# Two edge convolutions take five of sixteen tiles by matmul in place of four, a turn ahead, and GpSimd alone splits the edge attributes

## The chip, the cores and the metric

One core of a Trainium2 chip runs the whole program. The metric is the device time of one execution in microseconds. Engines are called as in the profile: PE (TensorE), DVE (VectorE), ACT (ScalarE), POOL (GpSimd), SP (SyncE, which issues DMAs).

## What is computed

A graph of 3125 nodes with 96 features and 53125 edges (self-loops among them, sorted by target) runs through four residual layers with LayerNorm. Cut to what matters:

```python
def _egnn_conv(x, src, dst, edge_attr, W_msg, W_edge, W_root, b):
    msg = x[src] @ W_msg + edge_attr @ W_edge          # 53125 x 96, edge_attr 53125 x 32
    agg = jax.ops.segment_max(msg, dst, num_segments=x.shape[0])
    agg = jnp.where(jnp.isneginf(agg), 0.0, agg)
    return agg + x @ W_root + b
...
x = _layernorm(x + L0(x))       # 2 hops of a normalised adjacency
x = _layernorm(x + L1(x, edge_attr))  # leaky_relu(conv), twice, with _egnn_conv
x = _layernorm(x + L2(x))       # 16 hops with teleport
x = _layernorm(x + L3(x))       # GCN, graph norm, relu, GCN
```

## The kernel before

The stages follow one another, each in a block of its own that ends when all engines are done with it. First the program builds a dense matrix of edge counts (25 tiles of 125 rows) in SBUF; the hops of L0, L2 and L3 are matmuls with it, 128 columns of counts stationary and 192 columns (a 16-bit high and low part of 96 features) moving.

Beside the two hops of L0, `AttrHalves` splits the edge attributes into a high and a low 16-bit half for the convolutions, in 34 chunks of 80 x 625, with two buffers for each of raw, hi and lo. SP loads a chunk (L643), ACT casts it to hi (L660, placed by L855 to L857 between ACT's steps of the hops), POOL subtracts for lo (L667), SP stores both halves (L650) and loads the chunk after next into the buffer. At the end of the stage SP waits for all stores and parks the state in ten DMAs (L797).

Each `edge_conv` runs 26 turns of 16 tiles of 128 edges, four groups of four. It needs the rows y[src], 192 columns of 16 bits each, y being x @ W_msg in halves. Twelve tiles, three groups, are gathered from memory by POOL with indirect DMAs (L1225), one a tile, into two buffers of a turn; the four gathers of a group wait until the same group of two turns before was used (L1223, `s_msg`). `messages` multiplies the gathered rows by an identity, which turns them and adds hi and lo (L1244, L1245), on top of edge_attr @ W_edge (L1234), in one of four PSUM banks. The last group is *taken*: y lies in SBUF in 25 tiles of 125 nodes; ACT offsets the 512 source indices by the lane (L1345), DVE compares them with each tile's place (L1294), which gives a one-hot of 125 x 512, and PE multiplies y's tile (stationary) by the one-hot (moving), hi and lo one after the other: 50 matmuls (L1256, L1257) that sum in one bank.

DVE then runs a running maximum along the edges of each group (`scan`, L1304) with a mask that restarts it at each target (loaded by SP, L1193; attributes L1191), PE turns the result back (L1265), ACT copies it (L1351) and stores it (L1353). After the convolution the last edge of each target is fetched (L1385).

The order of each engine is written by hand. A turn on PE is

```python
messages(i, 0); take(i, 0, 1); turn_back(i - 1, 3)
messages(i, 1); take(i, 2, 3); turn_back(i, 0)
messages(i, 2); take(i, 4, 5); turn_back(i, 1)
take(i, 6, 7); edges(i, GG, False); turn_back(i, 2)
```

where the numbers of a take are chunks of three (the last of four) of the 25 tiles. DVE has two chunks of one-hots after each scan; the 13 slots for one-hots let it run four chunks ahead.

Of the kernel before, what the change touches and what calls it, by code (L numbers as in the profile page):

```python
# [23 lines left out]
P = 125  # L24
# [37 lines left out]
FROM_POOL = 12  # L62
# [4 lines left out]
MSGS = 4  # L67
# [559 lines left out]
class AttrHalves:  # L627


    def __init__(self, c, st, tag):  # L630
        def sb(name, dt):
            return st.enter_context(c["nc"].sbuf_tensor(f"{tag}_{name}", [HP, 2, PREP], dt))

        self.raw, self.hi, self.lo = sb("raw", F32), sb("hi", F16), sb("lo", F16)
        self.s_raw, self.s_stored = ([c["sem"](f"{tag}_{n}{k}") for k in range(2)] for n in ("raw", "stored"))
        self.s_hi, self.s_lo = c["sem"](f"{tag}_hi"), c["sem"](f"{tag}_lo")
        self.done = 0
# [18 lines left out]
    def scalar(self, act, n):  # L656
        act.wait_ge(self.s_raw[n % 2], 16 * (n // 2) + 16)
        if n >= 2:
            act.wait_ge(self.s_stored[n % 2], 32 * (n // 2))
        act.copy(self.hi[:, n % 2, :], self.raw[:, n % 2, :]).then_inc(self.s_hi, 1)  # L660
# [97 lines left out]
def hops(c, tag, h, x0, keep, teleport, count, norm=None, bias=None, out=None, halves=None, later=False):  # L758
# [6 lines left out]
    with ExitStack() as st:  # L765
# [14 lines left out]
        with nc.Block() as block:  # L780
# [47 lines left out]
            def _(act):  # L828
# [8 lines left out]
                def one(hop, t, n, last_hop):  # L837
# [17 lines left out]
                    while halves and halves.done < NPREP and halves.done * (count * T - 10) <= (hop * T + t) * NPREP:  # L855
                        halves.scalar(act, halves.done)
                        halves.done += 1  # L857
# [270 lines left out]
def edge_conv(c, tag, w_edge, y, ends=False):  # L1128
# [4 lines left out]
    idx_all = c["idx_all"]  # L1133
    last_it = N_IT - 1
    LEFT = E - (EP - GW)
    GG = FROM_POOL // GT
    with ExitStack() as st:
        sem = st.enter_context(phase_semaphores(nc))

        def sb(name, shape, dt):  # L1140
            return st.enter_context(nc.sbuf_tensor(f"{tag}_{name}", shape, dt))
        gat = sb("gathered", [ET, 2, FROM_POOL, 2 * F], F16)
        scanned = sb("scanned", [F, 2, GW], F32)
        attr = sb("attr", [AE, GT, GW], F16)
        mk = sb("mask", [F, GT, GW], BF16)
# [3 lines left out]
        srcs = sb("srcs", [128, GW], F16)  # L1149
        off = sb("offset_srcs", [P, GW], F16)  # L1150
        hot = sb("hot", [P, RING, GW], F16)
        lane = sb("lane", [P, 1], F32)
        none = sb("none", [1, F], F32) if ends else None
        s_none = sem(f"{tag}_none")
        msg = st.enter_context(nc.psum_tensor(f"{tag}_msg", [128, MSGS, BANK], F32))
        taken = st.enter_context(nc.psum_tensor(f"{tag}_taken", [128, 2, BANK], F32))
        tr = st.enter_context(nc.psum_tensor(f"{tag}_tr", [128, 2, BANK], F32))
        s_w, s_wf, s_we, s_init, s_zero, s_msg, s_scan, s_tr, s_back, s_srcs, s_off, s_hot, s_took = (
            sem(f"{tag}_{n}") for n in ("w", "wf", "we", "init", "zero", "msg", "scan", "tr", "back", "srcs", "off", "hot", "took"))
        s_gat = [[sem(f"{tag}_gat{k}_{g}") for g in range(GG)] for k in range(2)]  # L1160
        s_ea, s_mk = ([sem(f"{tag}_{n}{g}") for g in range(GT)] for n in ("ea", "mk"))
# [4 lines left out]

        def bank_of(i, g):

            return (msg[0:F, (i * GG + g) % MSGS, :]) if g < GG else taken[0:F, i % 2, :]

        def scans_before(i, g):

            if g == GG:
                return (i - 2) * GT + g + 1
            m = i * GG + g - MSGS
            return m // GG * GT + m % GG + 1

        with nc.Block() as block:
            @block.sync
            def _(sp):  # L1180
# [6 lines left out]
                def load_group(i, g, width):  # L1187
                    n = i * GT + g
                    sp.wait_ge(s_msg, n + 1)
                    for q in (0, AE // 2):  # L1190
                        sp.dma_start(attr[q:q + AE // 2, g, 0:width], halves_v[:, n * GW:n * GW + width]).then_inc(s_ea[g], 16)  # L1191
                    sp.wait_ge(s_scan, n + 1)
                    sp.dma_start(mk[:, g, 0:width], c["mask_d"][:, n * GW:n * GW + width].to_broadcast([F, width])).then_inc(s_mk[g], 16)  # L1193
# [3 lines left out]
                load_srcs(0, GW)  # L1197
                load_srcs(1, GW)
                if ends:
                    sp.wait_ge(s_none, 1)  # L1200
                    sp.dma_start(c["scan_d"][EP:EP + 1, :], none[:, :]).then_inc(s_none, 16)
                for i in range(N_IT):
                    for g in range(GT):
                        load_group(i, g, LEFT if i == last_it and g == GT - 1 else GW)
                        if g == 2 and 0 < i < last_it:
                            load_srcs(i + 1, LEFT if i + 1 == last_it else GW)
                if ends:
                    sp.wait_ge(s_none, 17)

            @block.gpsimd  # L1210
            def _(pool):
# [7 lines left out]

                for i in range(N_IT):  # L1220
                    for g in range(GG):
                        if i >= 2:
                            pool.wait_ge(s_msg, (i - 1) * GT + g + 1)  # L1223
                        for j in range(g * GT, g * GT + GT):
# [6 lines left out]
            def _(pe):  # L1231
                def edges(i, g, start):
                    pe.wait_ge(s_ea[g], 32 * i + 32)
                    return pe.matmul(bank_of(i, g), we[:, :], attr[:, g, :], start=start, stop=not start)  # L1234

                def messages(i, g):
                    if scans_before(i, g) > 0:
                        pe.wait_ge(s_scan, GT + scans_before(i, g))
                    edges(i, g, True)
                    pe.wait_ge(s_gat[i % 2][g], 16 * GT * (i // 2 + 1))  # L1240
                    for j in range(GT):
                        to = bank_of(i, g)[:, j * ET:(j + 1) * ET]
                        row = gat[:, i % 2, g * GT + j, :]
# [4 lines left out]
                def take(i, *chunks):  # L1248

                    for h in chunks:  # L1250
                        if h == 0 and scans_before(i, GG) > 0:
                            pe.wait_ge(s_scan, GT + scans_before(i, GG))
                        pe.wait_ge(s_hot, i * NC + h + 1)
                        for k, t in enumerate(CHUNKS[h]):
                            one_hot = hot[:, SLOTS[h % len(SLOTS)] + k, :]
                            pe.matmul(bank_of(i, GG), y[:, t, 0:F], one_hot, start=(t == 0), stop=False)  # L1256
                            last = pe.matmul(bank_of(i, GG), y[:, t, F:2 * F], one_hot, start=False, stop=False)  # L1257
# [9 lines left out]

                pe.wait_ge(s_we, 2)
                for i in range(N_IT):
                    messages(i, 0)  # L1270
                    take(i, 0, 1)
# [14 lines left out]
            def _(v):  # L1286
                def one_hots(i, *chunks):

                    for h in chunks if i < N_IT else ():
                        v.wait_ge(s_off, i + 2)  # L1290
                        if i * NC + h >= len(SLOTS):
                            v.wait_ge(s_took, i * NC + h - len(SLOTS) + 1)
# [4 lines left out]
                def scan(i, g):  # L1297
                    n = i * GT + g
                    k = g % 2
                    v.wait_ge(s_mk[g], 16 * i + 16)  # L1300
# [3 lines left out]
                    v.tensor_tensor_scan(scanned[0:F, k, :], mk[:, g, :], bank_of(i, g),  # L1304
                                         scanned[0:F, 1 - k, GW - 1:GW], ALU.add, ALU.max).then_inc(s_scan, 1)

                if ends:
                    v.memset(none[:, :], 0.0).then_inc(s_none, 1)
# [12 lines left out]
                v.memset(scanned[0:F, 1, GW - 1:GW], 0.0).then_inc(s_zero, 1)  # L1321
                v.wait_ge(s_zero, 1)
                v.wait_ge(s_w, 64)
                v.tensor_scalar(wf[:, :], wf[:, :], YS, None, ALU.mult).then_inc(s_wf, 1)
                v.wait_ge(s_wf, 1)
                v.tensor_copy(we[:, :], wf[:, :]).then_inc(s_we, 1)
                v.wait_ge(s_we, 1)
                v.tensor_tensor(we[64:AE, :], wf[64:AE, :], we[64:AE, :], ALU.subtract).then_inc(s_we, 1)
                one_hots(0, 0, 1, 2, 3)
                for i in range(N_IT):  # L1330
                    scan(i, 0)
                    one_hots(i, 4, 5)
                    scan(i, 1)
                    one_hots(i, 6, 7)
                    scan(i, 2)
                    one_hots(i + 1, 0, 1)
                    scan(i, 3)
                    one_hots(i + 1, 2, 3)

            @block.scalar  # L1340
            def _(act):
                def offset_srcs(i):

                    act.wait_ge(s_srcs, 16 * i + 16)
                    act.activation(off[:, :], srcs[0:P, :], ACT.Identity, bias=lane[:, 0:1]).then_inc(s_off, 1)  # L1345

# [10 lines left out]
                offset_srcs(0)  # L1357
                for i in range(N_IT):
                    if i:
                        send_back(i - 1, 3)  # L1360
                    send_back(i, 0)
                    if i < last_it:
                        act.wait_ge(s_hot, (i + 1) * NC)
                        offset_srcs(i + 1)
                    send_back(i, 1)
# [107 lines left out]
```

## Time and profile before

| | us |
|---|---|
| three runs | 2385.97, 2387.95, 2390.21 |
| profiled execution | 2390.54 |
| its span | 2388.7 |
| mean granted clock of PE | 0.915 |

The profile shows one execution. Its page lists busy time by engine and the costliest groups of instructions; a row there gives line, engine, operation, tile written and tiles read, shape, count, then busy time and mean duration in ns, then the engine's idle time just before them with what ended it ("issue": nothing that the profile shows; "remote": an engine or transfer that it can't name). Timelines list an engine's instructions with their start in us from the start of the span. Stretches (windows) sum each engine's busy time in a part of the span. By the timelines the stages lie so: the counts until 121, L0's hops until 256, the first convolution from 279 to 783, the second from 840 to 1350, L2's hops from about 1410.

### The profile page before, as it was taken

To read this page: it belongs to the slowest core of one execution; us is meant where nothing else is said; L and a number is where in the kernel's file an instruction comes from. 1 tells how busy PE (TensorE), PEld (TensorE's weight loads), DVE (VectorE), ACT (ScalarE), POOL (GpSimd) and SP (SyncE) were. 2 spreads that over 40 slices of the span, in tenths; PEclk is the share of its full clock that TensorE was granted. 3 is DMA by queue.
4 is the path that set the end of the run, shared out by engine and by line. 5 is a ranking of instruction groups with operands and counts; after the bars stand their busy time and mean duration, and the time that the engine had idled before them with its cause. 6 is when DMAs were issued, how large, how long until landed. Compare 5 with 4: busy or idle time off the path is not lost. (4 is left out here: it accounts for less than half of the span.)

```text
span 2388.7 us, 46635 instructions
## 1 busy us (share of the span) xinstructions
PE 2004.2 (84%) x18497; PEld 1661.3 (70%) x18497; DVE 1181.5 (49%) x3480; ACT 622.6 (26%) x1791; POOL 811.8 (34%) x742
## 2 busy tenths in 40 slices
PE   4588568888889348888989469999999999999868
PEld 3588435555555225554555369999999999999858
DVE  8934445555556225555555564444444444445435
ACT  6835211111111101111111123333333333333234
POOL 2534267677774367776777310000000000000000
PEclk9899779989999669998999779999999999999979
DMA  3034335455554334555555300000000000000000
GB/s 73 1 99 129 102 101 135 127 135 135 130 133 124 83 92 132 132 132 130 134 134 134 106 9 2 2 2 2 2 2 2 2 2 2 2 2 2 2 3 21
DMA packets 147835, 160.59 MB, mean 67 GB/s; under 512 B 43486, under 2 KB 132793, under 8 KB 147618
## 3 DMA queue, kind: packets, MB, share of 16 engines
q1 hardware_dynamic: 93561, 79.04, 12.7%
q0 software_dynamic: 22128, 34.74, 7.7%
q10 hardware_dynamic: 31928, 43.84, 5.1%
q8 instruction: 146, 2.39, 0.4%
q14 instruction: 72, 0.58, 0.1%
HBM read 101.76 MB, written 55.75 MB: 66 GB/s over the span
## 5 line engine op out<-in xcount | busy, mean ns | idle before, releaser
L1225 POOL DMA_INDIRECT c_gathered<-messages,idx_all x624 | 668.9, 1072 | 277.8 <-issue 177.3
L1257 PE MATMUL c_taken<-c_hot,rows 125*96 125x512 f16 x1300 | 519.6, 400 | 24.2 <-issue 23.4
L1256 PE MATMUL c_taken<-c_hot,rows 125*96 125x512 f16 x1300 | 521.9, 401 | 18.1 <-issue 17.5
L804 PE MATMUL l_ps<-rows,counts 125*128 125x192 f16 x5625 | 472.0, 248 | 60.8 <-DVE rows L876 55.1
L804 PEld LDWEIGHTS l_ps<-rows,counts 125*128 125x128 f16 x5625 | 468.7, 99 | 62.9 <-issue 55.3
L804 PE MATMUL l_ps<-l_u,counts 125*128 125x192 f16 x5625 | 470.2, 247 | 7.3 <-DVE l_u L900 4.4
L804 PEld LDWEIGHTS l_ps<-l_u,counts 125*128 125x128 f16 x5625 | 467.5, 98 | 8.8 <-DVE l_u L900 4.8
L1294 DVE TENSOR_SCALAR c_hot<-c_offset_srcs 125x512 f16<-125x512 f16 x1300 | 295.5, 290 | 157.0 <-PE c_taken L1257 77.0
L1351 ACT ACTIVATE c_back<-c_tr 128x384 f32<-128x384 f32 x208 | 102.1, 491 | 807.3 <-remote 358.6
L893 DVE SCALAR_TENSOR_TENSOR l_uf<-l_ps,l_cf,l_wide 125x96 f32<-125x96 f32 x400 | 127.2, 318 | 333.9 <-ACT l_wide L841 333.9
L1256 PEld LDWEIGHTS c_taken<-c_hot,rows 125*96 125x96 f16 x1300 | 168.6, 130 | 150.2 <-issue 61.9
L1257 PEld LDWEIGHTS c_taken<-c_hot,rows 125*96 125x96 f16 x1300 | 168.7, 130 | 139.5 <-issue 51.5
L1304 DVE TENSOR_TENSOR_SCAN c_scanned<-c_mask,c_scanned,c_msg 96x512 f32<-96x512 bf16 x156 | 198.4, 1272 | 100.2 <-DMA running_max<-c_back 41.0
L841 ACT ACTIVATE l_wide<-l_ps,l_cl 125x96 f32<-125x96 f32 x400 | 136.4, 341 | 312.0 <-PE l_ps L804 305.8
L1304 DVE TENSOR_TENSOR_SCAN c_scanned<-c_mask,c_scanned,c_taken 96x512 f32<-96x512 bf16 x52 | 66.3, 1276 | 201.7 <-remote 117.4
L1265 PEld LDWEIGHTS c_tr<-ident,c_scanned 96*128 96x128 f32 x832 | 96.0, 146 | 85.7 <-ACT c_back L1351 37.5
L1265 PE MATMUL c_tr<-ident,c_scanned 96*128 96x96 f32 x832 | 109.7, 253 | 42.2 <-DVE c_scanned L1304 28.9
L1245 PE MATMUL c_msg<-ident,c_gathered 128*96 128x128 f16 x624 | 97.2, 229 | 29.5 <-issue 29.4
L1244 PE MATMUL c_msg<-ident,c_gathered 128*96 128x128 f16 x624 | 96.3, 229 | 28.7 <-issue 28.7
L804 PE MATMUL g_ps<-rows,counts 125*128 125x192 f16 x1250 | 106.6, 250 | 11.1 <-DVE rows L876 11.1
L804 PEld LDWEIGHTS g_ps<-rows,counts 125*128 125x128 f16 x1250 | 105.9, 100 | 11.8 <-issue 11.5
L1245 PEld LDWEIGHTS c_msg<-ident,c_gathered 128*96 128x96 f16 x624 | 77.2, 131 | 50.4 <-issue 37.1
(252 smaller groups left out, 1569.7 us busy)
## 6 DMA issues: line engine op xcount, KB each, us to landing
running_max<-c_back ACTq DMA_DIRECT2D x208, 192.0 KB
c_attr<-attr_halves SPq DMA_DIRECT2D x412, 64.0 KB
c_mask<-segment_mask SPq DMA_DIRECT2D x206, 96.0 KB
c_gathered<-messages,idx_all POOLq DMA_INDIRECT x624
l0a_raw<-in_ea_t SPq DMA_DIRECT2D x34, 195.3 KB
c_srcs<-sources SPq DMA_DIRECT2D x50, 128.0 KB
attr_halves<-l0a_hi SPq DMA_DIRECT2D x34, 97.7 KB
attr_halves<-l0a_lo SPq DMA_DIRECT2D x34, 97.7 KB
```

Of the source, the lines that this page charges most:

```text
L804: return pe.matmul(ps[:, t % HB, 0:2 * F], at[:, k, t * P:t * P + 128], u[hop % 2][:, k, :], start=(k == 0), stop=(k == T - 1), skip_group ...
L841: act.activation(clo[:, b, :], ps[0:P, b, F:2 * F], ACT.Copy, scale=cl[:, t:t + 1]).then_inc(s_clo, 1)
L893: v.scalar_tensor_tensor(uf[:, t, :], ps[0:P, b, 0:F], cf[:, t:t + 1], clo[:, b, :], ALU.mult, ALU.add).then_inc(s_w, 1)
L1225: pool.indirect_dma_start(out=gat[:, i % 2, j, :], out_offset=None, in_=c["y_d"], in_offset=bass.IndirectOffsetOnAxis(ap=idx_all[:, i * IT ...
L1244: pe.matmul(to, row[:, 0:F], ident16[:, :], start=False, stop=False)
L1245: last = pe.matmul(to, row[:, F:2 * F], ident16[:, :], start=False, stop=(j == GT - 1))
L1256: pe.matmul(bank_of(i, GG), y[:, t, 0:F], one_hot, start=(t == 0), stop=False)
L1257: last = pe.matmul(bank_of(i, GG), y[:, t, F:2 * F], one_hot, start=False, stop=False)
L1265: last = pe.transpose(tr[0:ET, g % 2, j * F:(j + 1) * F], scanned[0:F, g % 2, j * ET:(j + 1) * ET], ident[0:F, 0:F])
L1294: last = v.tensor_scalar(hot[:, SLOTS[h % len(SLOTS)] + k, :], off[:, :], float(t * P - SRC_MID), None, ALU.is_equal)
L1304: v.tensor_tensor_scan(scanned[0:F, k, :], mk[:, g, :], bank_of(i, g), scanned[0:F, 1 - k, GW - 1:GW], ALU.add, ALU.max).then_inc(s_scan, 1)
L1351: act.activation(back[:, g % 2, :], tr[0:ET, g % 2, 0:GT * F], ACT.Copy, scale=1.0 / YS).then_inc(s_back, 1)
```

## The change

In `edge_conv`:

- Eleven tiles are gathered, five taken. Group 2 has three gathered tiles and one taken, group 3 four taken ones.
- A one-hot is now 125 x 640 and stationary, 128 columns at a time; y's tile moves with all its 192 columns. A turn's takes are 125 matmuls. They give rows as a gather does, in PSUM (four banks, three a turn), ACT copies them to SBUF (`evacuate`, three copies a turn), and `messages` treats them as gathered tiles, so that it has 32 identity matmuls a turn in place of 24.
- The takes of turn i+1 run within turn i, those of turn 0 ahead of the loop; DVE's one-hots and the loads of sources move ahead with them.
- `messages` writes one of two banks in place of four, attributes and masks have three buffers in place of four.
- Each gather from turn 2 on waits for an event of two turns before: for every third one `messages`, for the others a chunk of takes (`room`).

In `AttrHalves` the cast goes from ACT to POOL, one chunk ahead of the subtraction, and SP issues the next load ahead of the two stores.

```diff
-FROM_POOL = 12
+FROM_POOL = 11
...
         for n in range(NPREP):
             sp.wait_ge(self.s_lo, n + 1)
+            if n + 2 < NPREP:
+                load(n + 2)
             for to, half in zip(self.to_d, (self.hi, self.lo)):
                 sp.dma_start(...).then_inc(self.s_stored[n % 2], 16)
-            if n + 2 < NPREP:
-                load(n + 2)
...
     def gpsimd(self, pool):
-        for n in range(NPREP):
-            pool.wait_ge(self.s_hi, n + 1)
+        def cast(n):
+            pool.wait_ge(self.s_raw[n % 2], 16 * (n // 2) + 16)
             if n >= 2:
                 pool.wait_ge(self.s_stored[n % 2], 32 * (n // 2))
+            pool.tensor_copy(self.hi[:, n % 2, :], self.raw[:, n % 2, :]).then_inc(self.s_hi, 1)
+
+        cast(0)
+        for n in range(NPREP):
+            if n + 1 < NPREP:
+                cast(n + 1)
+            pool.wait_ge(self.s_hi, n + 1)
             pool.tensor_tensor(self.lo[...], self.raw[...], self.hi[...], ALU.subtract).then_inc(self.s_lo, 1)
...
+                def room(i, j):
+                    step, late = divmod(j, 3)
+                    if late == 0:
+                        pool.wait_ge(s_msg, (i + 1) * GT + step + 1)
+                    else:
+                        pool.wait_ge(s_took, (i + 1) * (NC - 1) + 2 * step + late)
...
+                        for j in tiles:
+                            if i >= 2:
+                                if j % GT == 0:
+                                    pool.wait_ge(s_msg, (i - 1) * GT + g + 1)
+                                room(i - 2, j)
                             pool.indirect_dma_start(
...
-                            pe.matmul(bank_of(i, GG), y[:, t, 0:F], one_hot, start=(t == 0), stop=False)
-                            last = pe.matmul(bank_of(i, GG), y[:, t, F:2 * F], one_hot, start=False, stop=False)
+                        return pe.matmul(acc[:, (NB * i + j // 2) % ACCS, j % 2 * (2 * F):(j % 2 + 1) * (2 * F)],
+                                         hot[:, slot + k, j * ET:(j + 1) * ET], y[:, t, :],
+                                         start=(t == 0 and j % 2 == 0), stop=(t == T - 1), skip_group_check=True)
...
+                takes(0, *range(NC))
                 for i in range(N_IT):
                     messages(i, 0)
-                    take(i, 0, 1)
+                    takes(i + 1, 0, 1)
                     if i:
                         turn_back(i - 1, 3)
                     messages(i, 1)
-                    take(i, 2, 3)
+                    takes(i + 1, 2, 3)
                     turn_back(i, 0)
                     messages(i, 2)
-                    take(i, 4, 5)
+                    takes(i + 1, 4, 5)
                     turn_back(i, 1)
-                    take(i, 6, 7)
-                    edges(i, GG, False).then_inc(s_msg, 1)
+                    messages(i, 3)
+                    takes(i + 1, 6, 7)
                     turn_back(i, 2)
...
+                def evacuate(i):
+                    act.wait_ge(s_msg, i * GT + GT)
+                    for b in range(NB):
+                        n = min(2, TAKEN - 2 * b)
+                        act.wait_ge(s_pair, NB * i + b + 1)
+                        act.activation(tak[:, 2 * b:2 * b + n, :], acc[...], ACT.Copy).then_inc(s_evac, 1)
```

How instructions stand on their engines. The names in brackets are the semaphores an instruction waits for; the kernel reuses them from stage to stage, so they carry the names of an earlier use. POOL in the stage of L0, before (b_cols is the one that says that a chunk's hi is cast, b_prev and b_x that a buffer's halves are stored):

```order
52 L667 TENSOR_TENSOR l0a_lo<-l0a_raw,l0a_hi 80x625 [waits b_cols] x2
53 L667 TENSOR_TENSOR l0a_lo<-l0a_raw,l0a_hi 80x625 [waits b_prev,b_cols]
54 L667 TENSOR_TENSOR l0a_lo<-l0a_raw,l0a_hi 80x625 [waits b_x,b_cols]
55 L667 TENSOR_TENSOR l0a_lo<-l0a_raw,l0a_hi 80x625 [waits b_prev,b_cols]
56 L667 TENSOR_TENSOR l0a_lo<-l0a_raw,l0a_hi 80x625 [waits b_x,b_cols]
```

and with the change (b_dst and b_src say that a raw chunk is loaded):

```order
52 L661 CAST l0a_hi<-l0a_raw 80x625 [waits b_dst]
53 L661 CAST l0a_hi<-l0a_raw 80x625 [waits b_src]
54 L668 TENSOR_TENSOR l0a_lo<-l0a_raw,l0a_hi 80x625 [waits b_cols]
55 L661 CAST l0a_hi<-l0a_raw 80x625 [waits b_prev,b_dst]
56 L668 TENSOR_TENSOR l0a_lo<-l0a_raw,l0a_hi 80x625 [waits b_cols]
57 L661 CAST l0a_hi<-l0a_raw 80x625 [waits b_x,b_src]
```

The wait for the store of a buffer (b_prev, b_x) has moved from the subtraction into the cast of the next chunk, which stands one subtraction earlier. SP at the same place, with the change (b_ev says that lo is done; before, the load stood behind the two stores):

```order
35 L643 DMA l0a_raw<-in_ea_t 80x625 x2
36 L643 DMA l0a_raw<-in_ea_t 80x625 [waits b_ev]
37 L652 DMA attr_halves<-l0a_hi 80x625
38 L652 DMA attr_halves<-l0a_lo 80x625
39 L643 DMA l0a_raw<-in_ea_t 80x625 [waits b_ev]
```

POOL at the start of a convolution, before (b_clear is `s_msg`):

```order
89 L1225 DMA c_gathered<-messages,idx_all 128x192 x24
90 L1225 DMA c_gathered<-messages,idx_all 128x192 [waits b_clear]
91 L1225 DMA c_gathered<-messages,idx_all 128x192 x3
92 L1225 DMA c_gathered<-messages,idx_all 128x192 [waits b_clear]
93 L1225 DMA c_gathered<-messages,idx_all 128x192 x3
```

and with the change (b_ceil is `s_msg`, b_load `s_took`):

```order
123 L1228 DMA c_gathered<-messages,idx_all 128x192 x22
124 L1228 DMA c_gathered<-messages,idx_all 128x192 [waits b_ceil]
125 L1228 DMA c_gathered<-messages,idx_all 128x192 [waits b_load] x2
126 L1228 DMA c_gathered<-messages,idx_all 128x192 [waits b_ceil]
127 L1228 DMA c_gathered<-messages,idx_all 128x192 [waits b_load,b_ceil]
128 L1228 DMA c_gathered<-messages,idx_all 128x192 [waits b_load]
```

The first 22 gathers (24 before) wait for nothing, as before; from then on every gather has a wait, where it was every fourth. PE, the end of group 2 of turn 0 and the takes behind it, with the change (b_step says that one-hots are there):

```order
752 L1250 MATMUL c_msg<-ident,c_gathered 96x128
753 L1249 MATMUL c_msg<-ident,c_evacuated 96x128
754 L1250 MATMUL c_msg<-ident,c_evacuated 96x128
755 L1261 MATMUL c_taken<-rows,c_hot 128x192 [waits b_step]
756 L1261 MATMUL c_taken<-rows,c_hot 128x192 x14
757 L1261 MATMUL c_taken<-rows,c_hot 128x192 [waits b_step]
758 L1261 MATMUL c_taken<-rows,c_hot 128x192 x14
759 L1288 MATMUL c_tr<-ident,c_scanned 128x96 [waits b_clear,b_asked]
```

Thirty narrow takes stand where twelve wide ones stood, and the eight identity matmuls of this group end with the one taken tile (c_evacuated).

## Rows read from the trace of the kernel before

**Rows 1.** The profile's page, its first line.

```profile
span 2388.7 us, 46635 instructions
```

**Rows 2.** Stretches: us, busy us (instructions) of PE, weight loads, DVE, ACT, POOL; granted clock, DMA.

```profile
279.00:783.00 504.00, 418.94 (x2444) 258.34 (x2444) 271.57 (x769) 69.62 (x130) 336.08 (x313) 0.90 0.49 126
840.00:1350.00 510.00, 420.88 (x2444) 259.58 (x2444) 271.17 (x758) 69.74 (x130) 333.09 (x313) 0.90 0.48 125
1440.00:1500.00 60.00, 60.00 (x730) 60.00 (x729) 24.30 (x88) 18.15 (x59) 0.00 (x0) 1.00 0.01 2
```

**Rows 3.** Timeline of PE, one step of turn 0 (start us, us, line, tile, idle before).

```profile
327.42 0.49 PE L1265 MATMUL c_tr<-ident,c_scanned 96*128 96x96 f32 x4
327.75 0.38 PE L1234 MATMUL c_msg<-c_attr,c_we 128*96 128x512 f16 x1
327.97 0.22 PE L1244 MATMUL c_msg<-ident,c_gathered 128*96 128x128 f16 x1
...
328.42 0.38 PE L1256 MATMUL c_taken<-c_hot,rows 125*96 125x512 f16 x1
...
331.01 0.49 PE L1265 MATMUL c_tr<-ident,c_scanned 96*128 96x96 f32 x4
```

**Rows 4.** Timeline of POOL, the first gathers of two turns, 21 turns apart.

```profile
351.05 0.94 POOL L1225 DMA_INDIRECT c_gathered<-messages,idx_all  x1 [0.90 <-remote]
...
736.51 0.94 POOL L1225 DMA_INDIRECT c_gathered<-messages,idx_all  x1 [1.92 <-remote]
```

**Rows 5.** Timeline of POOL, a train of gathers in the first convolution.

```profile
590.12 0.94 POOL L1225 DMA_INDIRECT c_gathered<-messages,idx_all  x1 [0.91 <-remote]
...
604.54 0.94 POOL L1225 DMA_INDIRECT c_gathered<-messages,idx_all  x1 [0.30 <-issue]
608.02 0.94 POOL L1225 DMA_INDIRECT c_gathered<-messages,idx_all  x1 [2.53 <-remote]
```

**Rows 6.** Timeline of PE, the same place.

```profile
605.29 0.38 PE L1256 MATMUL c_taken<-c_hot,rows 125*96 125x512 f16 x1 [1.81 <-issue]
...
608.22 0.63 PE L1257 MATMUL c_taken<-c_hot,rows 125*96 125x512 f16 x1
```

**Rows 7.** Timeline of POOL, the first train of the first convolution and what follows.

```profile
280.31 1.06 POOL L1225 DMA_INDIRECT c_gathered<-messages,idx_all  x1 [0.57 <-issue]
...
314.56 0.94 POOL L1225 DMA_INDIRECT c_gathered<-messages,idx_all  x1 [0.30 <-issue]
320.23 0.94 POOL L1225 DMA_INDIRECT c_gathered<-messages,idx_all  x1 [4.72 <-remote]
```

**Rows 8.** Timeline of ACT, the same place.

```profile
284.23 0.72 ACT L1345 ACTIVATE c_offset_srcs<-c_srcs,c_lane 125x512 f16<-125x512 f16 x1 [10.96 <-DMA c_srcs<-sources]
320.27 0.49 ACT L1351 ACTIVATE c_back<-c_tr 128x384 f32<-128x384 f32 x1 [35.31 <-remote]
```

**Rows 9.** The page's costliest groups, three of the convolutions'.

```profile
L1225 POOL DMA_INDIRECT c_gathered<-messages,idx_all x624 | 668.9, 1072 | 277.8 <-issue 177.3
...
L1294 DVE TENSOR_SCALAR c_hot<-c_offset_srcs 125x512 f16<-125x512 f16 x1300 | 295.5, 290 | 157.0 <-PE c_taken L1257 77.0
...
L1304 DVE TENSOR_TENSOR_SCAN c_scanned<-c_mask,c_scanned,c_msg 96x512 f32<-96x512 bf16 x156 | 198.4, 1272 | 100.2 <-DMA running_max<-c_back 41.0
```

**Rows 10.** Line 660 and line 667 by themselves: duration ns min/median/max, first to last start.

```profile
L660 ACT CAST l0a_hi<-l0a_raw x34: 697/714/718, 136.2 to 236.5; 80x625 f16<-80x625 f32 x34
L667 POOL TENSOR_TENSOR l0a_lo<-l0a_raw,l0a_hi x34: 1367/1372/1379, 137.0 to 237.3; 80x625 f16<-80x625 f32 x34
```

**Rows 11.** Timeline of SP, the first loads, the last stores and the parked states.

```profile
121.11 0.80 SPq L643 DMA_DIRECT2D l0a_raw<-in_ea_t  x2
...
239.03 0.43 SPq L650 DMA_DIRECT2D attr_halves<-l0a_lo  x1
241.18 13.94 SPq L797 DMA_DIRECT2D state_parked<-x_state  x10
```

**Rows 12.** Groups of POOL by line, one that has no input.

```profile
L322 POOL MEMSET counts<- 104x512 int32 x1 | 0.5, 514 | 0.0
```

More of the change, by code:

```diff
@@ L66 @@
 RING = 13
-MSGS = 4
+ACCS = 4
+AHEAD = 3
 AE = 4 * 32
@@ L1133, in edge_conv @@
     idx_all = c["idx_all"]
+    TAKEN = IT - FROM_POOL
+    TE = TAKEN * ET
+    NB = -(-TAKEN // 2)
     last_it = N_IT - 1
     LEFT = E - (EP - GW)
-    GG = FROM_POOL // GT
+    LEFT_TAKEN = E - (EP - TE)
+    by_dma = [list(range(g * GT, min(g * GT + GT, FROM_POOL))) for g in range(-(-FROM_POOL // GT))]
+    from_dma = [min(GT, max(0, FROM_POOL - g * GT)) for g in range(GT)]
     with ExitStack() as st:
@@ L1246, in messages, with take, one @@
                     last.then_inc(s_msg, 1)
[L1248 to L1255, printed above, removed]
-                            pe.matmul(bank_of(i, GG), y[:, t, 0:F], one_hot, start=(t == 0), stop=False)
-                            last = pe.matmul(bank_of(i, GG), y[:, t, F:2 * F], one_hot, start=False, stop=False)
+                def take(i, h):
+                    pe.wait_ge(s_hot, i * NC + h + 1)
+                    chunk = CHUNKS[h]
+                    slot = SLOTS[h % len(SLOTS)]
+                    def one(k, j):
+                        t = chunk[k]
+                        return pe.matmul(acc[:, (NB * i + j // 2) % ACCS, j % 2 * (2 * F):(j % 2 + 1) * (2 * F)],
+                                         hot[:, slot + k, j * ET:(j + 1) * ET], y[:, t, :],
+                                         start=(t == 0 and j % 2 == 0), stop=(t == T - 1), skip_group_check=True)
+                    if 0 < h < NC - 1:
+                        for k in range(len(chunk)):
+                            for j in range(TAKEN):
+                                last = one(k, j)
+                    else:
+                        for b in range(NB):
+                            if h == 0 and b == 0 and i >= 2:
+                                pe.wait_ge(s_evac, NB * (i - 1))
+                            if h == 0 and b > 0 and i >= 1:
+                                pe.wait_ge(s_evac, NB * (i - 1) + b)
+                            for j in range(2 * b, min(2 * b + 2, TAKEN)):
+                                for k in range(len(chunk)):
+                                    last = one(k, j)
+                            if h == NC - 1:
+                                last.then_inc(s_pair, 1)
+                    if h < NC - 1:
                         last.then_inc(s_took, 1)
@@ L1266, in turn_back, with takes @@
                     last.then_inc(s_tr, 1)
+                def takes(i, *chunks):
+                    if i < N_IT:
+                        for h in chunks:
+                            take(i, h)
                 pe.wait_ge(s_we, 2)
+                takes(0, *range(NC))
                 for i in range(N_IT):
                     messages(i, 0)
-                    take(i, 0, 1)
+                    takes(i + 1, 0, 1)
                     if i:
@@ L1299, in scan @@
                     k = g % 2
-                    v.wait_ge(s_mk[g], 16 * i + 16)
+                    v.wait_ge(s_mk[n % AHEAD], 16 * (n // AHEAD) + 16)
                     v.wait_ge(s_tr, n + (GT - 1))
@@ L1345, in offset_srcs @@
                     act.activation(off[:, :], srcs[0:P, :], ACT.Identity, bias=lane[:, 0:1]).then_inc(s_off, 1)
+                def evacuate(i):
+                    act.wait_ge(s_msg, i * GT + GT)
+                    for b in range(NB):
+                        n = min(2, TAKEN - 2 * b)
+                        act.wait_ge(s_pair, NB * i + b + 1)
+                        act.activation(tak[:, 2 * b:2 * b + n, :],
+                                       acc[:, (NB * i + b) % ACCS, 0:n * 2 * F].rearrange("p (j f) -> p j f", f=2 * F),
+                                       ACT.Copy).then_inc(s_evac, 1)
                 def send_back(i, g):
@@ L1357, in _ @@
                 offset_srcs(0)
+                act.wait_ge(s_we, 2)
+                act.wait_ge(s_hot, NC)
+                offset_srcs(1)
+                if ends:
+                    act.wait_ge(s_none, 17)
+                evacuate(0)
                 for i in range(N_IT):
```

138 lines of the change are left out of this document (65 added, 73 removed).

## The prediction

> **What bounds the kernel now.** I read the profile from the span inwards: the windows of the stages, then the costliest groups, then the timelines of PE, POOL, ACT and SP where the change acts. The span is 2388.7 us [rows 1]; the execution took 2390.5, the median of the three runs is 2388, so on the scale of the median every sum below is 2.6 lower. The two edge convolutions last 504 and 510 us, with PE busy for 419 and 421 of them, at a granted clock of 0.90, and POOL for 336 and 333 [rows 2]. PE is the engine the convolutions wait for, but it is not at its peak there. In a clean stretch one step of a turn takes 3.59 us from transposes to transposes: 0.33 for four transposes, 0.22 for an edge matmul, 0.45 for eight identity matmuls (0.056 each), 2.59 for twelve matmuls of 512 columns (0.216 each) [rows 3]. A turn of 50 such takes, 24 identity matmuls, 4 edge matmuls and 16 transposes would be 10.8 + 1.34 + 0.88 + 1.32 = 14.3 us. The gather groups show how long it is: from 351.05 to 736.51 lie 21 turns, 18.36 us each [rows 4]. So some 4 us of every turn are not work.
>
> Where they go is seen around 600 us. POOL issues twelve gathers in a row without a pause, from 590.12 to 605.48 [rows 5]. Near the end of that train PE stands idle for 1.81 us before 605.29, with nothing that it waits for ("issue"); POOL then has to wait (2.53 us before 608.02), and PE runs again, more slowly at first: a take lasts 0.63 in place of 0.38 [rows 3, 6]. The start of a convolution shows the same at a larger scale: 28 gathers without a pause from 280.31 to 315.50, and ACT's first copy back, due after the first step, comes at 320.27 [rows 7, 8]. I take the long unbroken trains of gathers to be what stalls PE; the rows show that they coincide, not why.
>
> POOL's own pace is next behind: 0.94 us and 0.30 of pause for a gather in an undisturbed train [rows 5], 668.9/624 = 1.07 and 0.30 on average [rows 9]; 12 of them are 16.5 us of the 18.36.
>
> **The change, part by part.**
>
> PE in the convolutions: a turn takes 125 matmuls of 192 columns in place of 50 of 512. The hops run this very form: 730 in 60 us, 0.082 each, at full clock [rows 2]. So 10.3 us, with 32 identity matmuls 1.8, edges 0.9, transposes 1.3: **14.3 us, as before**. PE's work neither grows nor shrinks; it takes five tiles in the time of four.
>
> POOL in the convolutions: 11 gathers, at 1.25 us 13.75, in place of 12. On top comes what the one-hots cost them. Before, a mean gather is 0.13 us over the undisturbed one, 1.6 us a turn, beside 25 one-hots of 290 ns [rows 9]. One-hots of 640 columns are a quarter wider, so 2.0 us: **15.75 us a turn**. The Trainium skill ("SBUF — State Buffer", section "SBUF: two separate sides") says that a VectorE operation in a two-port mode locks GpSimd out of writing descriptors. Taken for every one-hot, 12 gathers and 7.25 us of one-hots would be 22.2 us, more than the turn of 18.36; so here it holds for a part of them at most.
>
> DVE: 25 one-hots of 0.29 x 1.25 = 9.1, four scans 5.1 [rows 9]: 14.2 us, beside PE's, and free of PE's waits for the most part because the takes run a turn ahead. ACT gains three evacuations, under 2.5 us a turn (a copy of 80x625 takes it 0.71 [rows 10]), on an engine that idles most of the convolution; they stand between copies back that are not late. SP loads the same bytes into three buffers in place of four; each still has over two steps, 7 us, before its use. I cost these at nothing; if a load comes late, PE waits for it at each step.
>
> Gathers one by one behind events: a gather is released by PE's progress, so when PE stalls POOL soon runs out of releases, the train breaks, and PE goes on. I take it that stalls are gone for the most part, and then the longest of the three engines sets the turn: POOL's 15.75 (bounds 14.3, PE alone, and 18.36, nothing gained).
>
> Start and end of a convolution: the first 22 gathers wait for nothing, until 280.3 + 22 x 1.25 = 307.8. Before, the train ended at 315.5, and POOL's next gather and ACT's copy came 4.7 us later [rows 7, 8]; so now 312.5. The takes of turn 0 stand ahead of it; the offsets are there at 285 [rows 8] and they need 10.3 us, so they are done within that time. Then 25 turns, and a last one without takes with its drain, some 8 us: the convolution ends at 320.5 + 25 T against 783. T = 15.75 gives 714.3, **68.7 us less; two convolutions, -137**.
>
> AttrHalves: this part runs beside the two first hops, and its end is theirs: SP's last stores are issued at 239.03, and the parked states behind them end at 241.18 + 13.94 = 255.1, where the hop block ends too [rows 11]. Before, the 34 chunks are 3.04 us apart (137.0 to 237.3) [rows 10], because two buffers are in flight: 6.08 between chunks of one buffer is 1.2 for SP's three issues, 2.8 until the load lands, 0.71 ACT's cast and 1.37 POOL's subtraction. Now POOL casts itself, and casts n+1 ahead of subtracting n. The cast of n+1 waits until n-1 is stored, and the subtraction of n, ready long since, stands behind it in POOL's order. So only one chunk is in flight: from the end of a subtraction 2.5 us until it is stored (237.3 + 1.37 to 241.18) [rows 10, 11], 0.45 more because the load is now issued ahead of the stores, a cast, and 1.37. No row shows this cast. POOL's memset of 104x512, which reads nothing, takes 0.51 [rows 12], its subtraction with two inputs 1.37; I take 0.9, the middle, since a cast has one input. Period 2.5 + 0.45 + 0.9 + 1.37, with handovers 5.3 us (4.9 to 5.75). The Trainium skill ("GPSIMD Engine Reference", section "Elementwise — side-by-side cycle accounting") gives 1.03 to 1.8 cycles an element for one input at 1.2 GHz: an estimate of 0.54 to 0.94 us for 625; by its middle the sum below would be 5 us less. The first load is issued at 121.1 [rows 11] and lands 2.8 later, two casts and a subtraction end at 127.5, the 34th 33 x 5.3 later at 302.4, it is stored at 304.9, ten issues of 0.43 for the parked states follow: 309.2 against 255.1. **+54 us** (+41 to +69). Before, PE's hops covered the halves; after 255 nothing does, because the block ends with SP.
>
> Sum: 2390.5 - 137 + 54 = 2307.5; on the median's scale **2305 us**.
>
> **The rivals.**
>
> 1. No stall is left and the one-hots cost POOL nothing more: PE sets the turn, T = 14.3. The end is 678, 105 less in each: 2390.5 - 210 + 54 - 2.6 = 2232. For it: the hops run 60 us without a gap [rows 2]. Against it: 13.75 + 1.6 on POOL, by the mean gather. 0.14.
>
> 2. Slower: POOL, at 15.75 us now longer than PE's 14.3, lags behind its releases, so it hardly ever waits at an event, its trains remain unbroken, and PE stalls, and runs slowly after each stall, as now. Before, the turn was 1.9 us over POOL's 16.5 [rows 4, 9]; with that, T = 17.65, -42.5 for both, and the halves' +54 decides: 2390.5 + 11.5 - 2.6 = 2399; with the halves at +69, 2414. The point of balance is T = 17.4. For it: pacing breaks a train only if POOL has time to spare. Against it: a stalled PE releases nothing, so each stall should be short. 0.25.
>
> 3. The halves do not cost it: if the cast of n+1 finds its buffer free, the period stays at POOL's 0.9 + 1.37 = 2.3 and the hops' own end remains: 2305 - 54 = 2251. Against it: the wait is written so, and the row of the parked states shows 2.5 us from a subtraction to its store. 0.07.
>
> 4. Between forecast and rival 2, T from 16.7 to 17.4: 2352 to 2388. 0.12.
>
> **How the numbers follow.** The forecast, T from 14.8 to 16.7 and halves +41 to +69, has 0.42; its own range is 2245 to 2365. Two in ten may be left out, so the whole range reaches from 2235 (just above rival 1) to 2410 (rival 2 with most of its bound). A measurement of this kernel tells about 0.2%, 5 us. Faster: forecast, rivals 1 and 3, and nearly all of 4, 0.71; same 0.05; slower 0.24.
>
> **What would show it.** Right: the last parked states end near 309 and the subtractions are 5.3 us apart, with POOL's idle time before the casts put down to the stores; convolution windows of some 435 us; gathers of one position 15.75 us apart; PE's clock above 0.95 in them. Wrong: halves 3 us apart (rival 3); turns of 17 us or more with PE idle by "issue" and unbroken trains on POOL (rival 2); turns of 14.3 with POOL waiting at every step (rival 1); PE waiting for attributes, masks or evacuations at each step, which I cost at nothing.

## The result, and the profile after

The changed kernel takes 2442.6 us (median of 8 runs, 2438.5 to 2445.3), the kernel before 2388.7 beside it: a ratio of 1.0227, 95% interval 1.0210 to 1.0244. It is 54 us **slower**, where 2305 and a range up to 2410 were forecast. The profiled execution has a span of 2443.6 us.

The stretch behind the hops and the two convolutions, in the windows of the changed kernel (columns as in [rows 2]):

```profile
256.00:315.00 59.00, 0.19 (x1) 0.22 (x2) 0.00 (x0) 0.00 (x0) 20.45 (x20) 0.50 0.30 86
338.00:842.00 504.00, 419.54 (x4602) 380.19 (x4602) 296.98 (x767) 103.74 (x208) 294.70 (x287) 0.93 0.49 126
902.00:1402.00 500.00, 419.98 (x4602) 378.81 (x4602) 294.78 (x757) 103.73 (x208) 291.53 (x286) 0.93 0.49 126
```

In these 59 us PE is busy for 0.19, DVE and ACT not at all; of the engines POOL alone works, for 20.45. The convolutions last 504 and 500 us, against 504 and 510 in [rows 2]. So the loss is the halves', and the convolutions gained next to nothing.

The halves in the timeline of SP and in POOL's cast by itself (line 661), answering to [rows 10, 11]:

```profile
308.08 0.42 SPq L652 DMA_DIRECT2D attr_halves<-l0a_lo  x1
310.15 4.13 SPq L798 DMA_DIRECT2D state_parked<-x_state  x10
```

```profile
L661 POOL CAST l0a_hi<-l0a_raw x34: 701/704/1123, 123.3 to 304.4; 80x625 f16<-80x625 f32 x34
its engine sat idle before it (us, times) until:
  DMA attr_halves<-l0a_lo: 113.8, 32
```

The parked states end at 314.3 in place of 255.1: 59.2 us. POOL waits 3.56 us (113.8/32) before each cast, for the store of the chunk before last.

The convolutions, on the page:

```profile
L1261 PE MATMUL c_taken<-rows,c_hot 125*128 125x192 f16 x6500 | 643.5, 254 | 147.3 <-issue 114.4
...
L1228 POOL DMA_INDIRECT c_gathered<-messages,idx_all x572 | 586.5, 1025 | 372.9 <-issue 142.1
...
L1327 DVE TENSOR_SCALAR c_hot<-c_offset_srcs 125x640 f16<-125x640 f16 x1300 | 343.2, 325 | 277.2 <-remote 124.2
```

POOL is far from the bound: 1025 ns a gather, 0.05 us less than before in spite of wider one-hots, and 231 us of idle time beyond its own pauses. PE loses 114 us at its narrow takes by "issue". The length of a turn can be read off a window: 180 gathers of POOL lie between 400 and 700, 11 a turn, so 18.3 us a turn; before, 196 by 12, 18.4.

```profile
400.00:700.00 300.00, 264.82 (x2959) 243.86 (x2957) 187.93 (x480) 65.90 (x131) 185.06 (x180) 0.96 0.52 134
```

### The profile page after: what moved, and what is told of

It reads as the page before. It is cut to its first block and busy times, and to the rows that moved or that the text cites. A ratio compares the mean times of both kernels' runs of the same rounds, so it can differ in the third digit from the quotient of the medians.

```text
span 2443.6 us, 55646 instructions
## 1 busy us (share of the span) xinstructions
PE 1997.6 (82%) x22813; PEld 1899.3 (78%) x22813; DVE 1234.0 (50%) x3480; ACT 670.6 (27%) x1913; POOL 754.2 (31%) x724
## 3 DMA queue, kind: packets, MB, share of 16 engines
q8 instruction: 180, 2.95, 0.5%
## 5 line engine op out<-in xcount | busy, mean ns | idle before, releaser
L1261 PE MATMUL c_taken<-rows,c_hot 125*128 125x192 f16 x6500 | 643.5, 254 | 147.3 <-issue 114.4
L1261 PEld LDWEIGHTS c_taken<-rows,c_hot 125*128 125x128 f16 x6500 | 558.0, 101 | 198.4 <-issue 183.5
L1228 POOL DMA_INDIRECT c_gathered<-messages,idx_all x572 | 586.5, 1025 | 372.9 <-issue 142.1
L1327 DVE TENSOR_SCALAR c_hot<-c_offset_srcs 125x640 f16<-125x640 f16 x1300 | 343.2, 325 | 277.2 <-remote 124.2
L1337 DVE TENSOR_TENSOR_SCAN c_scanned<-c_mask,c_scanned,c_msg 96x512 f32<-96x512 bf16 x208 | 264.4, 1271 | 125.4 <-DMA running_max<-c_back 54.5
L1387 ACT ACTIVATE c_evacuated<-c_taken 128x384 f16<-128x384 f32 x156 | 64.7, 437 | 178.5 <-PE c_taken L1261 92.0
L895 DVE TENSOR_TENSOR l_uf<-l_uf,l_wide 125x96 f32<-125x96 f32 x400 | 103.0, 258 | 13.6
L848 ACT ACTIVATE l_u<-l_uf 125x96 f16<-125x96 f32 x225 | 63.6, 283 | 146.3 <-DVE l_uf L895 135.5
L1250 PE MATMUL c_msg<-ident,c_gathered 128*96 128x128 f16 x572 | 85.3, 224 | 3.5 <-issue 3.3
L1240 PE MATMUL c_msg<-c_attr,c_we 128*96 128x512 f16 x208 | 82.0, 394 | 7.3 <-issue 6.4
```

What stands on the lines that cost most here:

```text
L895: v.tensor_tensor(uf[:, t, :], uf[:, t, :], xa[:, t, :], ALU.add).then_inc(s_uf, 1)
L1228: pool.indirect_dma_start(out=gat[:, i % 2, j, :], out_offset=None, in_=c["y_d"], in_offset=bass.IndirectOffsetOnAxis(ap=idx_all[:, i * IT ...
L1240: pe.matmul(msg[0:F, k, :], we[:, :], attr[:, n % AHEAD, :], start=True, stop=False)
L1250: last = pe.matmul(to, row[:, F:2 * F], ident16[:, :], start=False, stop=(j == GT - 1))
L1261: return pe.matmul(acc[:, (NB * i + j // 2) % ACCS, j % 2 * (2 * F):(j % 2 + 1) * (2 * F)], hot[:, slot + k, j * ET:(j + 1) * ET], y[:, t, :],
L1327: last = v.tensor_scalar(hot[:, SLOTS[h % len(SLOTS)] + k, :], off[:, :], float(t * P - SRC_MID), None, ALU.is_equal)
```

## The experiments

**1. Which part costs what.** Four kernels: the change with the old halves (`halves_old`), the kernel before with the new halves (`conv_old`), the change with the cast in turn (`halves_in_turn`), and that cast in the kernel before (`halves_in_turn_only`). The cast in turn is

```diff
-        cast(0)
         for n in range(NPREP):
-            if n + 1 < NPREP:
-                cast(n + 1)
+            cast(n)
             pool.wait_ge(self.s_hi, n + 1)
```

> The changed kernel with AttrHalves as it was (cast on ACT, load behind the stores). Theory 1: the whole loss of 54 us is the serial halves (the parked states end at 314.3 in place of 255.1, 59 us) and the convolutions gained almost nothing: 2384 us, within 0.3% of before. Rival: the halves only moved work (the hops run without ACT's waits beside them), so that undoing them gives back less than 40: above 2400.

> The kernel before with only the new AttrHalves. Theory 1: the halves alone cost 59 us: 2447 us, slower than the whole change. Rival, as above: below 2430.

> The changed kernel, with POOL casting chunk n just ahead of subtracting chunk n, in place of one chunk ahead; nothing else. If only the order on POOL keeps two chunks from being in flight, the subtractions come 2.8 us apart (3.45 for the store, 0.70 and 1.37, for two chunks), the halves end near 220, behind them only the hops' own end, which needs no ACT wait any more: stage of L0 over near 240 in place of 314, so about 2370 us. Rival: POOL's cast itself or SP's order of load and stores is what costs, and the period stays above 4: 2410 or more.

> The kernel before with POOL's cast in turn, without the new convolution. With the whole change it gave a ratio of 0.990. The run with the old halves put the new convolution at 0.996. If the two add up, this is 0.994, some 14 us under before, which is what ACT's waits cost PE in the hops (15 us).

Measured against the kernel before: 0.9962 (0.9943 to 0.9982), 1.0249 (1.0225 to 1.0274), 0.9902 (0.9878 to 0.9927) and 0.9914 (0.9887 to 0.9941). So the new halves alone cost 59 us, the new convolution alone saves 9, and the cast in turn alone saves 21 (14 were expected): the new convolution on top of it adds nothing that this can tell. With the cast in turn the halves end early, and POOL's work is no trouble to PE (line 661 of `halves_in_turn` by itself, then a window over its hops):

```profile
L661 POOL CAST l0a_hi<-l0a_raw x34: 701/704/1124, 123.8 to 223.8; 80x625 f16<-80x625 f32 x34
```

```profile
125.00:215.00 90.00, 90.00 (x1080) 89.82 (x1078) 52.98 (x133) 32.62 (x139) 62.97 (x59) 0.99 0.48 131
```

The same 34 casts are 3.0 us apart in place of 5.5. POOL is busy for 63 of these 90 us, the DMA share is 0.48, and PE does not stand still at all.

**2. What holds PE up in the convolutions.** From here on, a time without an interval is that of a single execution. Without the gathers of turns 2 to 25:

```diff
-                for i in range(N_IT):
+                for i in range(2):
                     for g, tiles in enumerate(by_dma):
...
-                    if from_dma[g]:
+                    if from_dma[g] and i < 2:
                         pe.wait_ge(s_gat[i % 2][g], ...)
```

> The changed kernel without the gathers of turns 2 to 25 in both convolutions (the rows of turns 0 and 1 stay in the buffers and are used again), and without PE's wait for them. Theory 2: gathers, by what POOL or their transfers do to PE, cause PE's idle time by issue: turns of 14.3 to 15 in place of 18.2, some 170 to 200 us less than 2443: 2245 to 2275. Rival: PE is held up by the chain of its own neighbours (one-hots, scans, evacuations) and the turn stays above 17: over 2380.

2256.5 us. From 400 to 700 PE gets through 3711 matmuls, 177 a turn, so 14.3 us a turn, at full clock:

```profile
400.00:700.00 300.00, 299.85 (x3711) 291.80 (x3710) 240.45 (x609) 83.78 (x168) 0.00 (x0) 1.00 0.46 133
```

So PE's sum was right, and one-hots, scans, evacuations, masks and attributes are hidden. It also gives a measure: 300/3711 is 0.0808 us a matmul, by which the 2959 of the changed kernel's window need 239 us. Of the 61 us beyond that, 35 are idle time; its granted clock is 0.96 in place of 1.00, which I estimate at 12 more (0.04 of 300). Next, the same bytes by plain transfers, from SP and from POOL:

```diff
-                            pool.indirect_dma_start(out=gat[:, i % 2, j, :], ...)
+                            at = (i * IT + j) * ET % 2944
+                            pool.dma_start(gat[:, i % 2, j, :], c["y_d"][at:at + ET, :])
```

> The changed kernel with the eleven indirect gathers of each turn replaced by eleven plain transfers of 128 consecutive rows, same bytes into the same tiles, issued by SP a turn ahead (the rows are not the edges' own). Theory 2a: it is POOL's making of the gathers that holds PE up, not the bytes: turns of 14.3, and no stall at the start either, 2220 to 2260 us. Theory 2b: it is the transfers: turns stay at 17 or more, over 2380.

> The same plain transfers issued by POOL in the gathers' places, with the gathers' waits. If the indirect form, made by POOL's cores, is what costs PE its 4 us a turn, they cost nothing: turns of 14.3 to 14.6, 2220 to 2260 us. If any transfer that POOL issues does it: turns of 17 or more, over 2380.

2240.7 and 2217.7 us. The plain transfers that POOL issues, with the gathers' own waits, leave PE at 3704 matmuls in 300 us, though they come mostly 0.75 to 1.5 us apart, no sparser than gathers in a train. Neither bytes nor POOL's issuing hold PE up; the indirect form does. Half the rows in a gather, and fewer gathers (in the loop over a group's tiles `tiles[::2]`, `tiles[:3]`):

> The changed kernel with eleven gathers of 64 rows in place of 128 in the turns from 2 on (the other half keeps old rows). If it is the number of row addresses that POOL turns into transfers: half of them cost nothing, as six gathers did, turns of 14.3, about 2250 us. If it is the number of gather instructions, or POOL being busy at all: turns of 17 or more, over 2390.

> The changed kernel with six of the eleven gathers (every other one of a group) in the turns from 2 on; the other tiles keep old rows. If each gather costs PE a fixed time, 4.0/11 = 0.36 us: turns of 14.3 + 2.2 = 16.5, 2350 us. If only POOL's unbroken trains cost PE, as I had it in the prediction, trains are gone at half the load: turns near 14.5, 2250 us.

> The changed kernel with nine of the eleven gathers in the turns from 2 on (tiles 3 and 7 keep old rows). Eleven gathers gave turns of 18.2 (0.60 a us), twelve 18.9 (0.63 a us), six 14.3. If there is a rate that PE's standstills hold POOL to, about 0.6 a us: nine gathers need 14.9, turns of 14.3 to 15.2, about 2265 us. If each gather beyond some six adds its share: 18.2 - 2 x 0.8 = 16.6, about 2365.

2451.6, 2251.8 and 2358.8 us. With 64 rows a gather still takes POOL 0.97 us and the turn stays at 18.2 (181 gathers in the window): instructions count, not rows. Six gathers cost nothing (14.3 us a turn), nine 2.2 us (164 gathers, 16.5). This is not a fixed price a gather, and a ceiling on the rate, by which I had 2265 us for nine, fell with it.

**3. What spreading does.** Without the new events (`room(i - 2, j)` left out), and six gathers in one train at the start of a turn:

> The changed kernel without the new events, so that the first gather of a group waits for the messages of two turns before and the others for nothing, as before the change. If the spreading does what I took it to do, its loss shows: longer trains, turns above 18.8, over 2465 us. If it does nothing: turns of 18.2, within 0.5% of 2443.

> Six gathers a turn as in the run with six, which cost nothing when each had its own event (1.75 us and more apart), but now issued in one train at the start of a turn, 1.25 us apart, and then none for half a turn. If gathers back to back stop PE after a few of them: turns of 15.5 and more, over 2310 us. If only the count over a longer time matters: 14.3, 2252 us as then.

2573.7 and 2524.9 us. Six gathers, free when each has its own event, make a turn of 20 us when they come 1.25 us apart. POOL and PE in that kernel's timelines:

```profile
509.07 0.94 POOL L1227 DMA_INDIRECT c_gathered<-messages,idx_all  x1 [13.20 <-PE c_msg L1249]
...
515.34 0.94 POOL L1227 DMA_INDIRECT c_gathered<-messages,idx_all  x1 [0.30 <-issue]
529.43 0.94 POOL L1227 DMA_INDIRECT c_gathered<-messages,idx_all  x1 [13.14 <-PE c_msg L1249]
```

```profile
512.51 1.31 PE L1260 MATMUL c_taken<-rows,c_hot 125*128 125x192 f16 x12
515.38 0.59 PE L1260 MATMUL c_taken<-rows,c_hot 125*128 125x192 f16 x5 [1.56 <-issue]
516.24 0.76 PE L1260 MATMUL c_taken<-rows,c_hot 125*128 125x192 f16 x4 [0.28 <-issue]
517.67 1.60 PE L1260 MATMUL c_taken<-rows,c_hot 125*128 125x192 f16 x9 [0.67 <-issue]
```

PE stops 4.7 us into the train, and again and again until 517.67, 1.4 us after its end; then POOL is idle for 13 us and nothing is made up. The idle time is not the whole price. Behind the first of these standstills PE is granted the lower clock (0.50, which is 1.2 GHz) for 6.8 us (columns as in [rows 2]):

```profile
516.40:523.20 6.80, 6.13 (x40) 5.39 (x39) 4.69 (x11) 1.18 (x3) 0.00 (x0) 0.50 0.36 101
```

From 400 to 700 its granted clock is 0.85. With 0.0808 us a matmul the 2636 there need 213 us; of the 87 beyond, 39 are idle time, and I estimate the clock at 45 (0.15 of 300). Which distance is large enough? One, two and three small POOL operations behind each gather, on the kernel with the cast in turn:

```diff
                             ).then_inc(s_gat[i % 2][g], 16)
+                            for _ in range(2):
+                                pool.wait_ge(s_pad, len(pads))
+                                pads.append(pool.iota(pad[:, :], ...).then_inc(s_pad, 1))
```

> The changed kernel with the cast in turn (2362 us), and a small POOL operation on one column (0.14 us, with its wait on the one before) behind each gather from turn 2 on. If it is gathers back to back that stop PE, a gap of some 0.6 us between them gives PE back part of its 4 us: turns of 16.5 to 17.5, 2300 to 2330 us. If it is their rate over some ten us, the gap only slows POOL: turns of 18.2 to 19, 2360 to 2400.

> The changed kernel with the cast in turn and two small POOL operations behind each gather from turn 2 on. One gave gathers 1.27 us apart in a train and changed nothing (18.3 a turn, 2357 us), three gave 1.67 apart, no idle time of PE by issue, and POOL as the bound (11 x 1.84 with the one-hots' share, 20.2 a turn, 2439 us). Two give some 1.47 apart, 1.64 with the one-hots' share. If PE keeps up with that, POOL sets the turn at 18.0: 2345 us, and PE's idle time by issue is near nothing; if it doesn't, PE's idle time by issue stays and the turn is 18.5 or more, 2370.

> The same with three such operations behind each gather, a gap of about 1 us. Back to back: PE stops no more, POOL needs 11 x 2.0 = 22 us and sets the turn: 2540 us with PE idle only for gathers. Rate: the same time, so that only PE's idle time by issue tells them apart here: near nothing in the first case, as much as now in the second.

2357.4 us; a ratio of 0.9925 (0.9899 to 0.9950); 2439.3 us, where 2540 was expected. With three, PE waits for gathers and hardly by "issue" (waits of PE from 400 to 700):

```profile
PE c_msg L1254 <- DMA c_gathered<-messages,idx_all: 62.4, 31, 3.5
PE c_msg L1254 <- issue: 1.5, 3, 0.9
```

That PE waits there leaves open whether it could use the rows faster. The first four turns show that it can: rows are still ahead, the gathers come 1.65 us and more apart, and PE gets through a turn in 14.4 us (706 matmuls in 57.5):

```profile
296.40:353.90 57.50, 57.24 (x706) 55.41 (x705) 48.47 (x125) 14.36 (x29) 45.39 (x114) 1.00 0.54 152
```

At 1.67 us apart PE keeps going, at 1.27 it doesn't; at 1.47 it still does stop (16.6 us in 300 at the takes, 25.5 with one operation), and POOL's extra time takes the rest. So there was nothing to win between.

**4. The start, and twelve gathers.** The first train cut to eleven gathers (`elif i == 1: room(0, j)`), twelve gathers in place of eleven, both on the cast in turn, and the two operations in all turns:

> The changed kernel with the cast in turn (2362 us), and the eleven gathers of turn 1 held by the events of turn 0, so that eleven in place of 22 gathers run free at the start of a convolution. If PE's standstill at the start (350 to 370) is the train's doing, PE is free again some 4 us after an eleven-gather train, turn 0 starts near 18 us after the first gather in place of 38, 20 us less in each convolution: 2322 us. Rival: the start waits for something else (the one-hots of turn 0, the evacuation) and the time stays at 2355 to 2362.

> The changed kernel with the cast in turn, and twelve gathered and four taken tiles, the numbers of before. PE's own work falls by 25 x 0.082 = 2.06 us a turn. If a gather costs PE 0.36: turns of 14.3 - 2.06 + 12 x 0.36 = 16.6, just under POOL's 12 x 1.35 = 16.2 to 16.8: about 16.8 in place of 18.2, 52 turns: 2362 - 73 = 2290 us. If POOL sets the turn already, a twelfth gather makes it longer: 18.5 and more, 2380.

> The same with the two operations behind the gathers of turns 0 and 1 too, so that the first train is slower. If PE keeps up with gathers 1.47 apart, its standstill at the start goes, turn 0 starts 20 us after the first gather in place of 38, and POOL, 286 gathers at 1.64 us, sets the convolution's 470 us in place of 500: 2362 - 60 = 2300 us. If it doesn't: 2360 or more.

Ratios of 0.9913 (0.9886 to 0.9940), 1.0028 (1.0010 to 1.0046) and 0.9842 (0.9805 to 0.9878). At the start of the changed kernel's first convolution PE crawls, one matmul in 0.7 us or a multiple of it, until 3.4 us after the last of 22 gathers (365.30 + 0.94):

```profile
361.97 0.32 PE L1261 MATMUL c_taken<-rows,c_hot 125*128 125x192 f16 x1 [0.36 <-issue]
364.07 0.32 PE L1261 MATMUL c_taken<-rows,c_hot 125*128 125x192 f16 x1 [1.78 <-issue]
...
369.67 2.56 PE L1261 MATMUL c_taken<-rows,c_hot 125*128 125x192 f16 x15 [1.08 <-issue]
```

With eleven, the second turn gives back what the first wins (a turn of 31 us by the starts of its first edge matmuls), and the time is that of the cast in turn. Twelve gathers make the turn 18.9 (191 in the window), though PE has 2 us less to do; its granted clock in that window is 0.87, against 0.96. The slower train in all turns gives the lowest ratio here, 1.6% under the kernel before, but its 2364 us are far from the 2300 that were expected if PE kept up with it.

## Why the prediction was wrong

- **AttrHalves: right.** One chunk in flight because POOL's order puts the waiting cast ahead of a subtraction that is ready; +54 forecast, +59.2 measured. The cast is cheaper than I took it (0.70 for 0.9), the wait for the store longer (3.56 for 2.95). The estimate from the Trainium skill ("GPSIMD Engine Reference", section "Elementwise — side-by-side cycle accounting"), 0.54 to 0.94 us, covers the 0.70.
- **PE's 14.3 us: right**, where nothing disturbs it (`no_gathers`, `six_gathers`).
- **"I take it that stalls are gone for the most part, and then the longest of the three engines sets the turn": wrong**, and with it the 137 us. The premise, that long unbroken trains stall PE, was taken from trains of twelve and more in the kernel before [rows 5, 7]. In the changed kernel four gathers 1.25 us apart are enough. The turn stayed at 18.3 in place of 15.75, which is nearly all of the 138 us between forecast and result.
- **What a stall costs: half seen.** The slow takes behind a standstill (0.63 us in place of 0.38) are the clock: the kernel before is granted 0.51 from 607.2 to 610.6. The prediction took them from the row without a cause. The clock above 0.95 that it named as a sign came out at 0.93 in both convolutions.
- **POOL's 15.75: beside the point.** A gather took 1.03 us in place of the 1.13 that I gave it, and POOL waited some 4 us in each turn.
- **The spreading: right in kind.** Without it the change takes 2574; with it the convolutions are back where they were.
- **Start of a convolution: nearly right.** PE is free 31 us after the first gather (338.69 to 369.67), where the forecast had 32; but the takes of turn 0 were not done by then, and its first edge matmul comes at 376.6, 6 us late.
- **Rival 2** (0.25) was the nearest: it had the side and the place, not the reason (POOL did wait at its events, and PE stopped all the same), and its 2399 was short by 0.65 us a turn and 5 us at the halves.

What the narrow takes change is the number of PE's instructions: two, a load and a matmul, for 0.082 us in place of 0.216. Counted in the traces (a train has pauses of at most 0.75 us; a standstill is over 0.25 us by "issue"), PE gets through exactly 110 instructions (matmuls and loads) from the start of a train to its first standstill in 39 of the 48 trains of six in `six_train`, and through 111 to 133 in 32 of the 54 trains of four and more of the changed kernel, in 4.7 to 6.8 us. The first trains of the convolutions are left out of these counts. Before, trains of eight gathers, with 106 to 121 instructions of PE beside them, never stop it; nearly all longer ones do, after 133 and more, 10.6 us or later. That would fit a stock of instructions which is refilled too slowly while gathers follow one another.

The Trainium skill ("Runtime: NRT & Kernel Launch", section "Instruction fetch mechanics") tells of a queue of instructions that is refilled in blocks of 16 KiB, 256 instructions, at a cost mostly hidden. The trace shows such transfers, on a queue of their own on the page of the changed kernel:

```profile
q8 instruction: 180, 2.95, 0.5%
```

They go with PE's instructions: 180 for 45626 matmuls and loads, 146 for 36994 before, 253 each. None is under way from 349.6 to 380.4, a time in which PE crawls and then runs freely again, and none in 163 of the changed kernel's 175 standstills before takes. So such a transfer is not what PE waits for there. Whether its instructions are held up on their way from there to the engine is not shown, and why an indirect gather should do that stays open.

## What to carry to other kernels

An operation that waits belongs behind what is ready, on an in-order engine: a cast one chunk ahead made a ring of two buffers a ring of one, and cost 59 us where the cast in its turn saves 21. Idle time by "issue" on an engine beside another's trains of instructions is not cured by a balance of busy times: take the suspect out first (here one run without gathers), before any of its work is reshaped. And where that idle time hangs on how closely the other engine's instructions follow one another, measure the distance that is free: here 1.67 us was and 1.27 wasn't.

## What was not expected of the hardware

Indirect gathers by POOL, 1.25 us apart, stop PE at places where it waits for nothing; plain transfers of the same bytes by POOL, POOL's arithmetic at 70% of the time, and gathers 1.67 us apart do not. Behind standstills of 2.5 us in one train the granted clock was 0.50 for 6.8 us. No transfer of PE's instructions was under way in 163 of 175 standstills. The number of rows in a gather hardly matters, to POOL (0.97 us for 64, 1.03 for 128) or to PE.
